# First attention of a five-layer network: the maximum is subtracted on GpSimd and the exponential is taken after the transposes

## The chip, the cores and the metric

The kernel runs on one core of a Trainium2 chip. A core has five engines that run side by side, each working through its own list of instructions in order: TensorE (matmuls and transposes; PE in the profile, with PEld for the load of the stationary operand), VectorE (DVE), ScalarE (ACT), GpSimd (POOL) and SyncE (SP), which issues the DMAs. An engine waits for another by a semaphore. SBUF is the memory on the chip, PSUM holds what TensorE writes, in 8 banks of 512 columns. The metric is the device time of one execution in microseconds. Before the change it is 531.5 us, the median of three runs (531.05 to 532.32).

## What is computed

Five layers follow one another on 1024 tokens of 128 channels: a neighbourhood attention (L0), an attention over selected regions with a 5x5 convolution at its side (L1), a banded attention (L2) with a mixture of experts, a full attention (L3) and a second mixture of experts. The change is in the first. Its reference, cut to what matters:

```
attn = einsum(q * scale, k_nb)              # 8 heads of 16 channels, 7x7 neighbours of each pixel
attn = attn + bias                          # a table by relative position
attn = softmax(attn.reshape(..., k * k), axis=-1)
out  = einsum(attn, v_nb)
out  = out @ proj_w.T + proj_b              # and the residual is added
```

The softmax is computed as exp(score - row maximum), and the sum over a row comes with the product with the values, through a column of ones beside each head's values.

## The kernel before

**Tiles and heads.** The 1024 tokens (a 32x32 image) are 8 tiles of 128, and each tile has 8 heads, so that there are 64 units, counted by `m` or `n` from 0 to 63. A unit is 128 queries (partitions) by the keys of 10 image rows (320 columns), or of 7 rows (224) in the first and the last tile. One loop variable `s` counts steps, and each engine's program has a loop over `s` in which it does what belongs to the step; nothing but the order in these loops and the semaphores sets the order of the work.

**The steps of a unit.** (1) TensorE: score matmul into bank `s % 4`, at step `s` (`first_attention`). It may run when unit `s - 4` has been read out of the bank (`n0_sr`). (2) VectorE, same step: one operation reads the bank, adds the table, negates, writes to `arena` in SBUF and gives the row's minimum, which is minus the maximum, in `nmx` (the profile shows it as CUSTOM_DVE_ANT_0 with a short DVE_READ_ACCUMULATOR2_ANT behind, L1690). (3) ScalarE, two steps later (`N0_EXP`): exponential in place in `arena`, scale -1 and bias `nmx` (L762). (4) TensorE, five steps after the score (`N0_T`): three transposes of 128 columns (two in the first and the last tile) into bank 4 or 5, in turn (L1076). They wait for the exponential and for bank `m % 2` to have been copied out. (5) The copy from the bank to `pT` in SBUF: ScalarE for odd `m` (L727), VectorE for even `m` (L1657). (6) TensorE, at step `m + 7` for every fourth unit: the product of four units with the values, 24 short matmuls (`ps<-pT,vaug` or `ps<-pT,tabs`, L933, x24 in a row of the profile), into bank 6 or 7.

**The output of a tile.** When both halves of a tile (8 heads) are done, five more pieces follow at set steps: ScalarE copies the bank to `vsb` (L738, `o_copy` and `output_steps`; step 15 + 8t of tile t), TensorE transposes that twice (L1047, step 16 + 8t), VectorE divides by the sums and writes `oK` (L1665, L1666, step 17 + 8t), TensorE transposes it back (L1056, 18 + 8t), ScalarE copies it to `oT` (L732, 19 + 8t), TensorE multiplies with the projection weights (`ps<-oT,first`, 20 + 8t), VectorE adds bias and residual (L1677, 21 + 8t). On TensorE the output pieces of a step stand ahead of its score matmul, and the score ahead of the transposes. On ScalarE a step's order is exponential, copy of an odd unit, output piece.

**GpSimd** makes the masked queries `qr` of a tile, in one operation of 1024 columns a tile (L537, `split_stacks`), into two buffers. Behind them in its queue stand small operations on the folded biases for the second attention, the low part of the convolution weights (L610, 3200 columns), a memset of the padded image (L613), the root for the group norm that follows the attention, and then the same `split_stacks` for the second attention.

**The rest of the core's work** around the stage: ahead of it TensorE makes the bias tables and the stacked projections, behind it come a group norm (VectorE, with TensorE and GpSimd in between) and the second attention's projections.

## Time and profile before

The rows that the prediction works with stand in a section of their own below. This table is the frame.

| | before |
|---|---|
| median of three runs | 531.5 us |
| the profiled execution, its time / its span | 531.02 us / 529.2 us |
| PE busy over the span | 473.0 us (89%) |
| VectorE (DVE) busy | 310.4 us (59%) |
| ScalarE (ACT) busy | 243.0 us (46%) |
| GpSimd (POOL) busy | 132.8 us (25%) |
| mean granted clock of TensorE | 0.958 |
| first attention, first score to last residual | 40.7 to 101.5 us |

A busy engine in such a table is one whose records cover the time. Matmul records overlap, since a matmul's end is modelled and the next one starts before it, so 89% does not mean that TensorE could not do more. The chain that ended last, followed back from the last instruction, lies on TensorE for 74% of the span and on VectorE for 15%; in the first attention it runs along TensorE, with a piece on VectorE in each tile around `oK`. What a change is worth is read from the starts of instructions in the timeline of one tile, and from what stands beside the idle times in square brackets.

### The profile page before, as it was taken

How to read it: one execution, taken by the hardware profiler on the slowest of the kernel's cores; microseconds unless marked ns; L12 is line 12 of the kernel's file. 1: busy time of each engine (PE TensorE's matmuls, PEld its weight loads, DVE VectorE, ACT ScalarE, POOL GpSimd, SP SyncE). 2: the span in 40 equal slices, each digit the busy share in tenths (PEclk: the TensorE clock that was granted, in tenths of full speed). 3: DMA queues.
4: the chain of work that ended last, by engine and by line, in shares of the span. 5: the costliest groups of instructions: out<-in, count | busy, mean ns of one | idle time of the engine just before them, and what ended most of it. 6: DMA issues, size and time to landing. Idle time of an engine off the chain costs nothing.

```text
span 529.2 us, 9904 instructions
## 1 busy us (share of the span) xinstructions
PE 473.0 (89%) x3723; PEld 355.1 (67%) x3723; DVE 310.4 (59%) x878; ACT 243.0 (46%) x473; POOL 132.8 (25%) x187
## 2 busy tenths in 40 slices
PE   4988999797899999996498799999999899979994
PEld 3376776433477777774287679999999544567973
DVE  3867878477966676846456753333314661467367
ACT  0857787364155655552074385555440223310630
POOL 7622218103412332321350411111200500021000
PEclk9999999889799999999699699999999999979998
DMA  7000000000000000008000001111111000000001
GB/s 292 9 2 2 1 2 1 1 2 1 1 1 1 2 0 2 3 1 317 1 2 2 20 1 40 41 41 41 41 40 43 20 0 0 1 0 1 2 1 40
DMA packets 4681, 13.49 MB, mean 25 GB/s; under 512 B 466, under 2 KB 1562, under 8 KB 4250
## 3 DMA queue, kind: packets, MB, share of 16 engines
q1 hardware_dynamic: 4634, 12.86, 6.9%
q8 instruction: 30, 0.49, 0.4%
q14 instruction: 17, 0.14, 0.1%
HBM read 12.34 MB, written 0.52 MB: 24 GB/s over the span
## 4 chain that ended last, share of the span: by engine, by line
PE 74%; DVE 15%; ACT 4%; issue 3%; POOL 2%; DMA 1%; DVEq 1%; POOLq 0%
PE ps L933 68%; PE ps L1076 3%; DVE tabs L1568 2%; PE ps L943 2%; DVE st L1552 1%; POOL rstd L463 1%; PE ps L1056 1%; DVE oK L1666 1%; DVE nmx L1786 1%; DMA xT<-in_xT_dram 1%; DVE arena L1690 1%; ACT arena L812 1%; DVE kr L1717 1%; PE ps L1047 1%; DVE st L1533 1%
## 5 line engine op out<-in xcount | busy, mean ns | idle before, releaser
L933 PE MATMUL ps<-kr,qr 128*128 128x512 f32 (+3 forms) x328 | 92.7, 399 | 6.4 <-DVE kr L1717 2.4
L933 PEld LDWEIGHTS ps<-kr,qr 128*128 128x128 f32 x328 | 60.9, 193 | 23.5 <-issue 6.6
L847 ACT ACTIVATE arena<-ps,first 128x512 f32<-128x512 f32 x64 | 42.6, 688 | 38.6 <-PE ps L933 38.5
L933 PEld LDWEIGHTS ps<-fw,arena 128*128 128x128 f32 x512 | 58.3, 192 | 0.6
L933 PE MATMUL ps<-fw,arena 128*128 128x128 f32 x512 | 58.3, 275 | 0.0
L799 ACT ACTIVATE pT<-ps 128x512 f32<-128x512 f32 x64 | 38.2, 597 | 39.6 <-PE ps L933 39.0
L1786 DVE TENSOR_REDUCE nmx<-ps 128x1 f32<-128x512 f32 x64 | 43.7, 685 | 21.4 <-PE ps L933 21.0
L1903 DVE SCALAR_TENSOR_TENSOR aK<-ps,cw,aK 128x128 f32<-128x128 f32 x64 | 18.0, 345 | 63.4 <-PE ps L933 63.4
L1690 DVE CUSTOM_DVE_ANT_0 arena<-ps,tabs 128x320 f32<-128x320 f32 (+1 forms) x64 | 28.8, 459 | 14.7 <-PE ps L933 14.7
L463 POOL TENSOR_TENSOR rstd<-ve,nhalf 128x4 f32<-128x4 f32 x14 | 14.2, 1014 | 92.3 <-DVE ve L1561 92.1
L933 PE MATMUL ps<-pT,tabs 128*32 128x128 f32 (+2 forms) x576 | 34.7, 293 | 0.7 <-ACT pT L799 0.7
L762 ACT ACTIVATE arena<-arena,nmx 128x320 f32<-128x320 f32 (+1 forms) x64 | 32.1, 532 | 1.9 <-DVE nmx L1690 1.9
L933 PE MATMUL ps<-kr 128*128 128x512 f32 x76 | 31.3, 499 | 1.0 <-ACT kr L910 1.0
L715 ACT ACTIVATE pT<-ps,lowbias,islow 128x512 fp32r<-128x512 f32 x32 | 24.8, 777 | 14.4 <-PE ps L933 12.3
L1076 PE MATMUL ps<-ident,arena 128*64 128x128 f32 (+2 forms) x176 | 30.3, 277 | 1.1 <-ACT arena L762 0.5
L556 POOL TENSOR_TENSOR tabs<-vaug,ones 128x151 f32<-128x151 f32 x32 | 14.5, 454 | 64.0 <-PE ps L933 36.2
L933 PE MATMUL ps<-first 128*128 128x256 f32 x98 | 27.4, 431 | 1.1 <-ACT arena L750 0.7
L537 POOL TENSOR_TENSOR qr<-fw,mask 128x1024 fp32r<-128x1024 f32 x8 | 15.2, 1894 | 41.6 <-PE ps L933 35.8
L933 PEld LDWEIGHTS ps<-kr 128*128 128x128 f32 x76 | 13.8, 187 | 15.7 <-issue 13.6
L933 PEld LDWEIGHTS ps<-first 128*128 128x128 f32 x98 | 20.4, 218 | 4.3 <-ACT arena L750 0.9
L943 PE MATMUL ps<-ident,tabs 128*128 128x128 f32 x48 | 9.6, 335 | 14.9 <-DVE tabs L1568 14.8
L933 PEld LDWEIGHTS ps<-pT,tabs 128*32 128x32 f32 (+2 forms) x576 | 18.1, 111 | 6.5 <-issue 1.8
(311 smaller groups left out, 948.8 us busy)
## 6 DMA issues: line engine op xcount, KB each, us to landing
fw<-in_m_w_dram SPq DMA_DIRECT2D x2, 2048.0 KB, 10.0
fw<-in_m_w_dram SPq DMA_DIRECT2D x16, 256.0 KB, 2.9
convw<-in_convw_dram SPq DMA_DIRECT2D x1, 1600.0 KB, 10.8
rows<-in_rows_dram SPq DMA_DIRECT2D x1, 584.0 KB, 6.5
xT<-in_xT_dram SPq DMA_DIRECT2D x1, 512.0 KB, 3.6
out_dram<-aK SPq DMA_DIRECT2D x2, 256.0 KB, 2.3
w<-in_w_dram SPq DMA_DIRECT2D x1, 448.0 KB, 7.4
late<-in_late_dram SPq DMA_DIRECT2D x1, 360.0 KB, 11.3
```

Source lines behind the costliest of these rows:

```text
L463: pool.tensor_tensor(dst, src, nhalf[:, 0:n], ALU.pow).then_inc(S(f"{name}_root"), 1)
L537: pool.tensor_tensor(dst.rearrange("p (g a) n -> p g a n", a=2), qst[:, :, P * t:P * t + P].unsqueeze(2).broadcast_to([P, 4, 2, P]), mask[ ...
L715: act.activation(pT[:, u % 4, :].bitcast(F32R), ps[:, u % 4, :], ACT.Identity, bias=lowbias[:, layer, a, k:k + 1], scale=islow[:, low:low ...
L762: act.activation(v, v, ACT.Exp, bias=nmx[:, t, h:h + 1], scale=-1.0).then_inc(S("n0_p"), 1)
L799: act.activation(pT[:, u % 8, :], ps[:, 4 + u % 2, :], ACT.Exp).then_inc(S("n1_p"), 1)
L847: act.activation(hid(e)[:, c // 2, HALF * (c % 2):HALF * (c % 2) + HALF], ps[:, c % 4, :], func, bias=col("L2_ffn_b1", FC * e + c // 2)).t ...
L933: return pe.matmul(dst, lhsT, rhs, start=start, stop=stop, skip_group_check=True)
L943: ins = pe.transpose(ps[0:rows, bank, cols * j:cols * j + cols], src, ident[0:cols, 0:cols])
L1076: ins = pe.transpose(ps[0:n, 4 + m % 2, P * j:P * j + P], arena_s(m // NH8)[:, m % NH8, P * j:P * j + n], ident[:, :])
L1690: dve.tensor_tensor_reduce(arena_s(t)[:, h, 0:w], ps[:, s % 4, 0:w], tab[:, h, :, :].rearrange("p l j -> p (l j)"), -1.0, FMAX, ALU.add, A ...
L1786: dve.tensor_reduce(nmx[:, s // NH8, s % NH8:s % NH8 + 1], ps[:, s % N1_S, :], AX.X, ALU.max, negate=True).then_inc(S("n1_nmx"), 1)
L1903: dve.scalar_tensor_tensor(acc[:, t, :], ps[:, 4 + 2 * (e % 2) + t // 4, P * (t % 4):P * (t % 4) + P], cw[:, t, e:e + 1], acc[:, t, :], AL ...
```

## The change

VectorE's operation no longer negates: it stores the score and gives the maximum (scale 1, maximum in place of minimum). GpSimd then turns each unit's scores in place into maximum minus score, by one tensor_scalar with two operations (times -1, plus `nmx`). TensorE transposes that instead of the exponentials. ScalarE reads the transposed bank and writes exp(-x) to `pT`, for every unit; it thereby takes the place of the exponential in `arena` and of both copies, its own and VectorE's. GpSimd makes the masked queries of a tile by two tensor_scalar operations of 512 columns, one for each column of the mask, instead of one tensor_tensor of 1024, and it does so between its subtractions: those of tile t + 1 stand ahead of unit 0 of tile t. Everything on GpSimd that stood behind the queries (the folded biases and so on) now stands behind the 64 subtractions, and of those the root for the group norm and the memset come ahead of the convolution weights instead of behind them. The value product of four units waits for one counter instead of for both kinds of copy. TensorE's own list of matmuls and transposes stays the same in number and order; VectorE loses its 32 copies and keeps the order of the rest.

```
@@ -39,7 +39,6 @@
 
 CONV_STEPS, CONV_COPY, CONV_TURN, CONV_ADD = ((4, 33), (38, 72)), (34, 73), (36, 75), (37, 76)
 CONV_PASSES = 3 * 25
-N0_ACT = 2
...
     "scores_ps": [("n0_s", HEADS), ("n1_s", HEADS), ("n2_s", T * NH4), ("n3_s", T)],
     "scores_read": [("n0_sr", HEADS), ("n2_sr", T * NH4)],
     "row_maxima": [("n1_nmx", HEADS), ("n3_nmx", T)],
...
+    "less_maximum": [("n0_less", HEADS)],
     "with_values_ps": [("n0_pv", HEADS // 4), ("n1_pv", HEADS // 4), ("n2_pv", T), ("n3_pv", 2 * T)],
     "output": [("n0_o", T), ("n1_o", T), ("n2_o", T)],
     "turned_output_ps": [("n0_ot", T), ("n1_ot", T), ("n2_ot", T)],
...
@@ -522,41 +502,59 @@
                 pool.memset(w3o[U:U + 1, P:P + 1], 1.0).then_inc(S("w3_sums"), 1)
                 pool.wait_ge(*at("w3_sums", 1))
 
-            def split_stacks(name):
+            def first_queries(t):
+
+                if t >= 2:
+                    pool.wait_ge(*at("n0_s", NH8 * (t - 1)))
+                for a in range(2):
+                    pool.tensor_scalar(qr[:, t % 2].rearrange("p (g a) n -> p g a n", a=2)[:, :, a, :],
+                                       qst[:, :, P * t:P * t + P], mask2[:, a:a + 1], 0.0,
+                                       ALU.mult, ALU.add).then_inc(S("n0_qm"), 1)
+
+            def first_attention_shifts():
+
+                pool.wait_ge(*at("n0_st", 16))
+                first_queries(0)
+                first_queries(1)
+                for n in range(HEADS):
+                    t, h = divmod(n, NH8)
+                    if h == 0 and 1 <= t < T - 1:
+                        first_queries(t + 1)
+                    v = arena_s(t)[:, h, 0:n0_w(t)]
+                    pool.wait_ge(*at("n0_sr", n + 1))
+                    pool.tensor_scalar(v, v, -1.0, nmx[:, t, h:h + 1], ALU.mult, ALU.add).then_inc(S("n0_less"), 1)
+
...
@@ -589,7 +587,7 @@
             pool.tensor_tensor(w_kv, w1[:, 1, :], w1[:, 2, :], ALU.add).then_inc(S("kv_fold"), 1)
             pool.wait_ge(*at("kv_fold", 2))
             link(pool.memset(kv_high[:, :].bitcast(F32), 0.0))
-            split_stacks("n0")
+            first_attention_shifts()
             pool.wait_ge(*at("fold_turned", 2))
             link(pool.tensor_tensor(b_fold[:, :, :], b_turned[:, :, :], vcols[:, 8:16].rearrange("p (a k) -> p a k", a=2),
...
@@ -606,17 +604,17 @@
             pool.wait_ge(*at("row_in", 16))
             pool.tensor_tensor(w_fold[:, 3, :], w_fold[:, 3, :], row("L1_conv_bv_a"), ALU.add).then_inc(S("bias_fold"), 1)
             pool.wait_ge(*at("bias_fold", 2))
-            pool.wait_ge(*at("conv_w_high", 1))
-            pool.tensor_tensor(convw_low[:, :, :], convw[:, :, :], convw_high[:, :, :].bitcast(F32),
-                               ALU.subtract).then_inc(S("conv_w_low"), 1)
+            root("g", 1, gv[:, :], grs[:, :], 1)
             pool.wait_ge(*at("n0_sr", HEADS))
             pool.memset(kvpad[:, :, :], 0.0).then_inc(S("kvpad_zero"), 1)
             pool.wait_ge(*at("kvpad_zero", 1))
             pool.memset(vaug1[:, :, U:U + 1], 1.0).then_inc(S("ones_cols"), 1)
             pool.wait_ge(*at("ones_cols", 2))
-            root("g", 1, gv[:, :], grs[:, :], 1)
-
-            split_stacks("n1")
+            pool.wait_ge(*at("conv_w_high", 1))
+            pool.tensor_tensor(convw_low[:, :, :], convw[:, :, :], convw_high[:, :, :].bitcast(F32),
+                               ALU.subtract).then_inc(S("conv_w_low"), 1)
+
+            second_queries()
             token_root("ln2", 0)
             pool.wait_ge(*at("k_gathered", KV * T))
...
@@ -754,15 +745,13 @@
 
 
             for s in range(HEADS + N0_V + 17):
-                n = s - N0_EXP
-                if 0 <= n < HEADS:
-                    t, h = divmod(n, NH8)
-                    act.wait_ge(*at("n0_sr", n + 1))
-                    v = arena_s(t)[:, h, 0:n0_w(t)]
-                    act.activation(v, v, ACT.Exp, bias=nmx[:, t, h:h + 1], scale=-1.0).then_inc(S("n0_p"), 1)
                 m = s - N0_T
-                if 0 <= m < HEADS and by_act(m, N0_ACT):
-                    evac_pT("n0", m, P * len(n0_tiles(m // NH8)))
+                if 0 <= m < HEADS:
+                    w = P * len(n0_tiles(m // NH8))
+                    act.wait_ge(*at("n0_pt", m + 1))
+                    if m >= 8:
+                        act.wait_ge(*at("n0_pv", (m - 8) // 4 + 1))
+                    act.activation(pT[:, m % 8, 0:w], ps[:, 4 + m % 2, 0:w], ACT.Exp, scale=-1.0).then_inc(S("n0_p"), 1)
                 output_steps("n0", s - N0_V)
 
 
...
@@ -1062,16 +1051,16 @@
                     if s < HEADS:
                         t, h = divmod(s, NH8)
                         if h == 0:
-                            pe.wait_ge(*at("n0_qm", t + 1))
+                            pe.wait_ge(*at("n0_qm", 2 * (t + 1)))
                         if s >= N0_S:
                             pe.wait_ge(*at("n0_sr", s - N0_S + 1))
                         k0, k1 = n0_keys(t)
                         mm(ps[:, s % N0_S, 0:k1 - k0], qr[:, t % 2, h, :], kr[:, h // 2, k0:k1]).then_inc(S("n0_s"), 1)
                     m = s - N0_T
                     if 0 <= m < HEADS:
-                        pe.wait_ge(*at("n0_p", m + 1))
+                        pe.wait_ge(*at("n0_less", m + 1))
                         if m >= 2:
-                            copied(pe, "n0", m - 2, N0_ACT)
+                            pe.wait_ge(*at("n0_p", m - 1))
                         for j, n in enumerate(n0_counts(m // NH8)):
                             ins = pe.transpose(ps[0:n, 4 + m % 2, P * j:P * j + P],
                                                arena_s(m // NH8)[:, m % NH8, P * j:P * j + n], ident[:, :])
@@ -1080,8 +1069,7 @@
                     if 0 <= m < HEADS and m % 4 == 3:
 
                         t, h = divmod(m - 3, NH8)
-                        for i in range(4):
-                            copied(pe, "n0", m - 3 + i, N0_ACT)
+                        pe.wait_ge(*at("n0_p", m + 1))
                         if h == 0 and t >= 2:
                             pe.wait_ge(*at("n0_add", t - 1))
                         vs = n0_values(t)
...
@@ -1688,11 +1669,8 @@
                     if t >= 3 and h == 0:
                         dve.wait_ge(*at("n0_pt", NH8 * (t - 2)))
                     dve.tensor_tensor_reduce(arena_s(t)[:, h, 0:w], ps[:, s % 4, 0:w],
-                                             tab[:, h, :, :].rearrange("p l j -> p (l j)"), -1.0, FMAX,
-                                             ALU.add, ALU.min, nmx[:, t, h:h + 1]).then_inc(S("n0_sr"), 1)
-                m = s - N0_T
-                if 0 <= m < HEADS and not by_act(m, N0_ACT):
-                    evac_pT("n0", m, P * len(n0_tiles(m // NH8)))
+                                             tab[:, h, :, :].rearrange("p l j -> p (l j)"), 1.0, -FMAX,
+                                             ALU.add, ALU.max, nmx[:, t, h:h + 1]).then_inc(S("n0_sr"), 1)
             dve.wait_ge(*at("n0_add", T))
```

`second_queries` is the rest of `split_stacks` for the second attention, unchanged in what it does.

On ScalarE the order changes. Before, in the middle of a tile (L762 is the exponential in `arena`, L727 the copy of an odd unit, L738 and L732 the two output copies):

```order
L727 ACTIVATE pT<-ps 128x384
L762 ACTIVATE arena<-arena,nmx 128x320
L738 ACTIVATE vsb<-ps 128x256
L762 ACTIVATE arena<-arena,nmx 128x320
L727 ACTIVATE pT<-ps 128x384
L762 ACTIVATE arena<-arena,nmx 128x320 x2
L727 ACTIVATE pT<-ps 128x384
L762 ACTIVATE arena<-arena,nmx 128x320
L732 ACTIVATE oT<-ps 128x128
```

Now, with what each waits for (L754 is the exponential of a bank, which waits for the transposes, `turned_p_ps`):

```order
L754 ACTIVATE pT<-ps 128x384 [waits with_values_ps,turned_p_ps] x4
L729 ACTIVATE vsb<-ps 128x256 [waits with_values_ps]
L754 ACTIVATE pT<-ps 128x384 [waits with_values_ps,turned_p_ps] x4
L723 ACTIVATE oT<-ps 128x128 [waits turned_output_ps]
L754 ACTIVATE pT<-ps 128x384 [waits with_values_ps,turned_p_ps] x4
```

The copies to `vsb` and `oT` stood behind an exponential in `arena` of a unit three steps further on, that waits for VectorE only; they now stand behind the exponential of the bank that TensorE has transposed in the same step.

On GpSimd, from the first masked queries on, before:

```order
L537 TENSOR_TENSOR qr<-fw,mask 128x1024 x8
L594 TENSOR_TENSOR b_fold<-b_turned,first 128x8
L597 MEMSET b_fold 32x4
L431 AFFINE_SELECT b_fold<-b_fold 32x4 x2
L602 TENSOR_SCALAR lowbias<-b_fold,islow 128x4 x2
L607 TENSOR_TENSOR arena<-arena,rows 128x128
L610 TENSOR_TENSOR convw_low<-convw,convw_high 128x3200
L613 MEMSET tabs 128x1296
```

Now (five more pairs of such rows in the middle):

```order
L510 TENSOR_SCALAR qr<-fw,mask 128x4x128 x4
L525 TENSOR_SCALAR arena<-arena,nmx 128x224 x8
L510 TENSOR_SCALAR qr<-fw,mask 128x4x128 x2
L525 TENSOR_SCALAR arena<-arena,nmx 128x320 x8
...
L525 TENSOR_SCALAR arena<-arena,nmx 128x224 x8
L592 TENSOR_TENSOR b_fold<-b_turned,first 128x8
...
L443 TENSOR_TENSOR grs<-gv,nhalf 128x1
L609 MEMSET tabs 128x1296
L611 MEMSET tabs 128x8
L614 TENSOR_TENSOR convw_low<-convw,convw_high 128x3200
```

The 64 subtractions (L525) are new, each on the way from a unit's scores to its transposes, and the 3200 columns of convolution weights moved from inside the attention to behind it.

## Rows read from the trace of the kernel before

**Rows 1.** Windows: length; busy (x) of PE, PEld, DVE, ACT, POOL; PEclk; DMA, GB/s.
```profile
57.30:64.80 7.50, 7.26 (x88) 5.33 (x86) 6.00 (x24) 5.94 (x15) 1.91 (x2) 1.00 0.01 2
99.00:100.00 1.00, 0.37 (x3) 0.14 (x3) 0.50 (x2) 0.00 (x0) 0.00 (x0) 1.00 0.00 0
103.00:104.00 1.00, 0.27 (x2) 0.27 (x2) 0.58 (x3) 0.00 (x0) 0.00 (x0) 0.50 0.00 0
```
**Rows 2.** Timeline of TensorE, one tile: start us, duration us, what, [idle before].
```profile
63.01 1.00 PE L933 MATMUL ps<-pT,vaug 128*32 128x128 f32 x24
63.94 0.42 PE L933 MATMUL ps<-kr,qr 128*128 128x320 f32 x1
64.19 0.49 PE L1076 MATMUL ps<-ident,arena 128*128 128x128 f32 x3
64.52 0.44 PE L1047 MATMUL ps<-ident,vsb 128*128 128x128 f32 x2
64.71 0.40 PE L933 MATMUL ps<-kr,qr 128*128 128x320 f32 x1
64.94 0.49 PE L1076 MATMUL ps<-ident,arena 128*128 128x128 f32 x3
...
66.27 0.33 PE L1056 MATMUL ps<-ident,oK 128*128 128x128 f32 x1 [0.24 <-DVE oK L1666]
...
67.00 1.00 PE L933 MATMUL ps<-pT,vaug 128*32 128x128 f32 x24
...
68.19 0.49 PE L1076 MATMUL ps<-ident,arena 128*128 128x128 f32 x3
68.51 0.39 PE L933 MATMUL ps<-oT,first 128*128 128x128 f32 x2
...
70.50 0.65 PE L933 MATMUL ps<-pT,vaug 128*32 128x128 f32 x16
```
**Rows 3.** Timeline of VectorE in the same tile.
```profile
64.39 0.49 DVE L1690 CUSTOM_DVE_ANT_0 arena<-ps,tabs 128x320 f32<-128x320 f32 x1 [0.58 <-PE ps L933]
...
65.28 0.48 DVE L1690 CUSTOM_DVE_ANT_0 arena<-ps,tabs 128x320 f32<-128x320 f32 x1
...
65.92 0.29 DVE L1666 TENSOR_TENSOR oK<-ps,rs 128x128 f32<-128x128 f32 x1
```
**Rows 4.** Timeline of ScalarE in the same tile.
```profile
64.08 0.38 ACT L738 ACTIVATE vsb<-ps 128x256 f32<-128x256 f32 x1
...
65.47 0.49 ACT L727 ACTIVATE pT<-ps 128x384 f32<-128x384 f32 x1 [0.56 <-PE ps L1076]
65.86 1.00 ACT L762 ACTIVATE arena<-arena,nmx 128x320 f32<-128x320 f32 x2
...
67.95 0.27 ACT L732 ACTIVATE oT<-ps 128x128 f32<-128x128 f32 x1
```
**Rows 5.** The page's costliest groups: ScalarE's exponential of a full bank, second attention.
```profile
L799 ACT ACTIVATE pT<-ps 128x512 f32<-128x512 f32 x64 | 38.2, 597 | 39.6 <-PE ps L933 39.0
```
**Rows 6.** Groups by line and form, GpSimd: xcount | busy us, mean ns | idle before.
```profile
L537 POOL TENSOR_TENSOR qr<-fw,mask 128x1024 fp32r<-128x1024 f32 x8 | 15.2, 1894 | 41.6 <-PE ps L933 35.8 <-DVE fw L1623 5.8
...
L610 POOL TENSOR_TENSOR convw_low<-convw,convw_high 128x3200 fp32r<-128x3200 f32 x1 | 7.0, 7035 | 0.1
...
L649 POOL TENSOR_SCALAR bT<-nT,first 128x1024 f32<-128x1024 f32 x4 | 4.8, 1192 | 3.1 <-ACT nT L698 3.1
...
L584 POOL TENSOR_SCALAR tabs<-ones,first 128x128 f32<-128x128 f32 x1 | 0.4, 377 | 0.1
```
**Rows 7.** Timeline, start of the attention, ScalarE and then TensorE.
```profile
41.62 1.97 ACT L762 ACTIVATE arena<-arena,nmx 128x224 f32<-128x224 f32 x5 [1.93 <-DVE nmx L1690]
...
47.37 0.52 PE L1076 MATMUL ps<-ident,arena 128*128 128x128 f32 x3 [0.29 <-DVE pT L1657]
```
**Rows 8.** Timeline of GpSimd behind the attention: first queries of the second attention.
```profile
126.68 1.89 POOL L537 TENSOR_TENSOR qr<-fw,mask2n 128x1024 fp32r<-128x1024 f32 x1 [21.01 <-DVE fw L1623]
```
**Rows 9.** Timeline of GpSimd while VectorE adds two tensors in SBUF, first expert layer.
```profile
301.05 2.23 POOL L649 TENSOR_SCALAR cT<-nT,first 128x1024 f32<-128x1024 f32 x1
```

77 lines of the change are left out of this document (27 added, 50 removed).

## The prediction, made before the changed kernel had run

> **What bounds the stage now.** I read the page first: the chain that ended last lies mostly on TensorE, and the first attention is 61 of its 529.2 us, so the question is what TensorE waits for inside one tile. The windows come second: in a tile (7.5 us) PE is busy 7.26 us, VectorE 6.00, ScalarE 5.94 and GpSimd 1.91, at full clock [rows 1]. No engine has much left except GpSimd. The third view is TensorE's timeline of one tile, read by starts [rows 2]. From value product to the second next it takes 70.50 - 63.01 = 7.49 us, and the pattern repeats from tile to tile. The reader should see that nearly everything follows at once: the vsb transposes come 0.33 us behind the start of the three transposes ahead of them (64.19, 64.52), and so does the projection (68.19, 68.51: 0.32). One large gap stands there: the oK transpose at 66.27, released by VectorE. Its way is: vsb transposes 64.52, score 64.71, VectorE's read of a score 65.28, then the division, oK at 65.92 + 0.29 = 66.21 [rows 2, 3]. So 1.75 us pass from the vsb transposes to the oK transpose. The stage is bound by TensorE's order, with one wait per tile on VectorE.
>
> **What the change removes.** VectorE loses 32 copies of about 0.5 us, 4 a tile. Only what TensorE waited for counts. In the oK way, the score that stands in front of the division is read 0.45 us after its matmul starts when VectorE is free (63.94 to 64.39), and was read 0.57 us after it behind a copy (64.71 to 65.28) [rows 2, 3]. That gives 0.12 us a tile. Between the projection and the next value product TensorE took 70.50 - 68.51 = 1.99 us [rows 2], in which I put 0.2 us down to waits on copies; this is an estimate from the gaps between matmul starts. ScalarE does one exponential per unit in place of one exponential and half a copy. It was not what TensorE waited for, so that relief by itself is worth nothing.
>
> **What it adds on ScalarE.** Here is the main term. ScalarE works in order, and the copy to vsb now stands behind the exponential of the bank that TensorE transposed in the same step; TensorE's very next instructions are the vsb transposes, which wait for that copy. So TensorE must wait for: transposes done, exponential, copy. The prices: from the first transpose's start to ScalarE's start on that bank 0.53 us (64.94 to 65.47), from there to ScalarE's next start 0.39 us (65.47 to 65.86), since an instruction that reads PSUM lets the next one begin before its 0.49 us are over; the copy 0.38 us; from its end to TensorE 0.06 us (64.46 to 64.52) [rows 2, 4]. An exponential of 512 columns from PSUM takes 0.597 us and a copy of 384 takes 0.49 [rows 4, 5]; the nearest row for the new exponential is the copy of the same shape, and I take 0.49 and the same 0.39 to the next start.
>
> I now walk through the tile from a value product at 0, with the distances of rows 2 where nothing changes. Transposes at 1.18. Exponential 1.71, vsb copy 2.10 to 2.48, vsb transposes 2.54 where it was 1.51: 1.03 us lost. Score 2.73, read by VectorE at 3.18, oK 0.64 us behind that (65.28 to 65.92) at 3.82 to 4.11, oK transpose 4.17, which is 1.63 behind the vsb transposes where it was 1.75: 0.12 won. Value product 0.73 later (66.27 to 67.00) at 4.90, transposes 1.19 later at 6.09. The copy to oT has the same detour: exponential 6.62, oT 7.01 to 7.28, projection 7.33, 1.24 behind the transposes where it was 0.32: 0.92 lost. Then 1.99 us less the 0.2, plus 0.1, because two banks in turn allow one transpose group per 0.53 + 0.49 + 0.05 = 1.07 us and at TensorE's own pace two groups come a little closer than that once a tile. The next value product comes at 9.22, against 7.49. That is **1.73 us more a tile**.
>
> The pair of detours occurs in 7 tiles, that is for output of tiles 0 to 6; that of tile 7 comes when no exponentials are left. In the last one the banks hold 256 columns, and I take 1.5 us. Sum: 6 x 1.73 + 1.5 = 11.9 us.
>
> The Trainium skill (ScalarE: Activation LUTs, Rules for kernel authors) budgets about 0.3 us for each activation with a pointer bias and 0.83 ns for each element. For 384 columns that estimate is 0.62 us, 0.13 more than the 0.49 I took; with it each of the 14 detours would be 0.13 longer and the total 1.8 us higher. The row of the 512-column exponential, 0.597 us where the page's figure gives 0.72, speaks against the longer one [rows 5].
>
> **What it adds on GpSimd.** No row shows this operation with 320 columns. A tensor_scalar with a pointer takes 0.377 us for 128 columns and 1.192 for 1024 [rows 6], so on the line between them 0.46 us for 224, 0.55 for 320 and 0.73 for the 512 of a mask. Below that I set nothing cheaper than the 128-column row, 0.38; above it the tensor_tensor of 1024 columns, 1.894 us or 1.85 ns a column [rows 6], which gives 0.59 for 320. A tile then needs 8 x 0.55 + 2 x 0.73 = 5.9 us of GpSimd in 9.22, so it keeps up. A unit has five steps from its score to its transposes, and four of them take at least 70.50 - 67.00 = 3.5 us [rows 2]; read, subtraction and, for unit 0 of a tile, both masks ahead need 0.45 + 0.5 + 0.55 + 1.46 = 3.0 us. Hidden, in every tile but the first. There the reads come fast and GpSimd falls in a row behind them: start about 41.65 [rows 7], eight subtractions of 0.46, two masks, one of 0.55, done at 47.3, when the transposes of unit 8 started at 47.37 before [rows 7]. With a gap of 0.07 between instructions it is 0.7 us later, with the upper price 1.7. I take 0.4 us.
>
> The convolution weights, 7.04 us [rows 6], move behind the attention, but GpSimd sat idle 21.01 us there until 126.68 [rows 8], so the 9 us of root, memset and weights fit. The score reads of VectorE have one input in PSUM and one in SBUF, and GpSimd's masks took 1.894 us beside them as elsewhere; I charge VectorE nothing. If that cover were gone, each 0.1 us on a read would cost at most 0.1 on the oK way, 0.7 in all.
>
> **Sum.** 531.0 (profiled execution) + 11.9 + 0.4 = 543.3. The median of the runs is 0.5 above the profiled execution, so I forecast 543.8 us.
>
> **Rivals.**
> *Faster: the copies find room and only the relief is left.* If ScalarE's exponential were through before TensorE asks for vsb and oT, the 0.12 and 0.2 a tile remain: 7 x 0.32 - 0.4 = 1.8 us, that is 529.7. For it: the oK wait of rows 2 is real and VectorE's 6.00 us of 7.5 shrink by a quarter. Against: it needs the detour, 1.36 us from transposes to vsb transposes, to fit into 0.33. It decides if that distance stays below about 0.4.
> *Half: only one detour bites,* because the stretched tile has taken up the other on a way I do not see: 531.5 + 7 x (1.03 - 0.32) + 0.4 = 536.9. For it: waits in one chain often overlap. Against: the two lie 4 us apart, each with tight TensorE work between.
> *GpSimd becomes the bound.* It needs a subtraction of (9.22 - 1.46) / 8 = 0.97 us. For it: a tensor_scalar of 1024 columns took 2.23 us instead of 1.19 while VectorE added two SBUF tensors [rows 9, 6], 1.87 times as long. At that factor a tile is 8 x 1.03 + 2.7 = 10.9 us, 3.4 over before, 7 x 3.4 = 24: 556. Against: the masks beside the score reads, 1.894 us [rows 6], are not stretched. The Trainium skill (GPSIMD Engine Reference, Key points) says GpSimd contends with VectorE instructions that have two SBUF inputs or run in a two-port mode; by that rule, with which both rows agree, the score reads are harmless.
> *The clock falls.* With TensorE waiting some 2 us in every 9.2 its clock could drop to 1.2 GHz, as it did behind the attention (0.50 at 103 us) [rows 1]. Some 6.4 us of work a tile would double: 7 x 6.4 + 12 = 57 us, about 588. Against: at 99 to 100 us PE was busy 0.37 of 1.00 us and still had 1.00. The Trainium skill (TensorE: Matmul & The Clock Gate, PE-mode transpose) states that transposes do not count as busy for the clock as matmuls do; by that rule this kernel, whose detours follow transposes, is the more exposed, and so this rival stands here.
>
> **How the numbers follow.** Forecast 0.80, half 0.06, faster 0.05, GpSimd 0.07, clock 0.02. Bounds of the forecast's own terms: GpSimd's start -0.4 to +1.3, the detours 14 x 0.15 either way, the exponential +1.8, which makes 541 to 547.5. To hold 8 in 10 I widen to 538 to 549. About 0.2% (1.1 us) is what a measurement can tell from no change; only the faster case lies below, and a cancellation of errors might end within. Faster 0.05, same 0.02, slower 0.93.
>
> **What the changed profile would show.** Right: PE's start of the vsb transposes about 1.35 us behind the transposes before, released by ScalarE's vsb; the same for the projection and oT; a tile of 9.2 us; VectorE down to some 4 us a tile; subtractions of 0.5 to 0.6 us; clock 1.00. Wrong: waits of PE on GpSimd's arena in the middle tiles, PE waits on oK longer than before, exponentials far from 0.49 us, score reads longer than 0.49 us, or time lost behind the attention.

## The result, and the profile after

The changed kernel took **552.25 us** (median of 4 runs, 547.54 to 552.38); beside it the kernel before took 531.66 us (4 runs, 531.05 to 532.32). The ratio is 1.034, with a 95% interval of 1.029 to 1.039. The forecast was 543.8 us, its range 538 to 549. The direction was right and the size was not: 12.3 us of loss were forecast (over the 531.5 us that it started from) and 20.6 came. The ratios in this document leave out runs that lie over 1.5% above the fastest of their kernel.

The profiled execution took 552.3 us, with a span of 550.5 us. From the page, the three groups that are new or changed, ScalarE's exponential of the bank, GpSimd's subtraction and VectorE's score read (columns as in [rows 6]):

```profile
L1671 DVE CUSTOM_DVE_ANT_0 arena<-ps,tabs 128x320 f32<-128x320 f32 (+1 forms) x64 | 28.4, 463 | 36.9 <-PE ps L922 36.8
L754 ACT ACTIVATE pT<-ps 128x384 f32<-128x384 f32 (+1 forms) x64 | 29.3, 464 | 38.3 <-PE ps L1065 38.1
L525 POOL TENSOR_SCALAR arena<-arena,nmx 128x320 f32<-128x320 f32 (+1 forms) x64 | 32.4, 517 | 32.5 <-DVE nmx L1671 31.3
```

The window over one tile, value product to second next, which answers to the first of [rows 1]:

```profile
65.57:74.96 9.39, 7.51 (x86) 5.33 (x85) 4.39 (x20) 4.34 (x10) 5.56 (x11) 1.00 0.01 2
```

A tile takes 9.39 us where it took 7.50, at the full 2.4 GHz. PE's busy time has hardly moved (7.26 to 7.51), so the rest is waiting. VectorE fell from 6.00 to 4.39, ScalarE from 5.94 to 4.34, GpSimd rose from 1.91 to 5.56. Where TensorE waits is in its timeline of that tile, against [rows 2]:

```profile
65.57 1.00 PE L922 MATMUL ps<-pT,vaug 128*32 128x128 f32 x24
...
66.75 0.49 PE L1065 MATMUL ps<-ident,arena 128*128 128x128 f32 x3
68.10 0.44 PE L1036 MATMUL ps<-ident,vsb 128*128 128x128 f32 x2 [0.86 <-ACT vsb L729]
...
69.72 0.33 PE L1045 MATMUL ps<-ident,oK 128*128 128x128 f32 x1 [0.23 <-DVE oK L1647]
...
70.45 1.00 PE L922 MATMUL ps<-pT,vaug 128*32 128x128 f32 x24
...
71.63 0.49 PE L1065 MATMUL ps<-ident,arena 128*128 128x128 f32 x3
72.87 0.49 PE L922 MATMUL ps<-oT,first 128*128 128x128 f32 x2 [0.75 <-ACT oT L723]
...
74.96 0.41 PE L922 MATMUL ps<-pT,vaug 128*32 128x128 f32 x5
```

The vsb transposes start 1.35 us behind the transposes ahead of them (before 0.33), and the projection 1.24 us (before 0.32). ScalarE's timeline shows what stands in between: the exponential of the bank, then the copy.

```profile
67.28 0.49 ACT L754 ACTIVATE pT<-ps 128x384 f32<-128x384 f32 x1 [1.11 <-PE ps L1065]
67.66 0.38 ACT L729 ACTIVATE vsb<-ps 128x256 f32<-128x256 f32 x1
...
72.16 0.49 ACT L754 ACTIVATE pT<-ps 128x384 f32<-128x384 f32 x1 [1.11 <-PE ps L1065]
72.55 0.27 ACT L723 ACTIVATE oT<-ps 128x128 f32<-128x128 f32 x1
```

ScalarE had been idle for 1.11 us each time. It is not short of time; its order makes the copy late. The waits of TensorE summed over the whole attention (total us, times, longest) say the same, and that GpSimd is hardly waited for:

```profile
PE ps L1036 <- ACT vsb L729: 6.4, 8, 0.9
PE ps L922 <- ACT oT L723: 5.5, 8, 0.7
PE ps L1045 <- DVE oK L1647: 2.1, 8, 0.6
PE ps L1065 <- POOL arena L525: 0.7, 2, 0.4
```

Now the length of the whole attention. In the timeline of the kernel before, TensorE's first score and VectorE's last residual:

```profile
40.68 0.68 PE L933 MATMUL ps<-kr,qr 128*128 128x224 f32 x4
...
101.18 0.35 DVE L1677 SCALAR_TENSOR_TENSOR xT<-ps,first,xT 128x128 f32<-128x128 f32 x1 [1.28 <-PE ps L933]
```

And the same two in the timeline of the changed kernel:

```profile
39.70 0.68 PE L922 MATMUL ps<-kr,qr 128*128 128x224 f32 x4
...
113.55 0.35 DVE L1658 SCALAR_TENSOR_TENSOR xT<-ps,first,xT 128x128 f32<-128x128 f32 x1 [1.73 <-PE ps L922]
```

From 60.50 us it went to 73.85, **13.35 us more**. A small part of this is TensorE's clock, which fell inside the attention, at 110.4 us. The changed kernel's windows (columns as in [rows 1]):

```profile
39.70:110.00 70.30, 56.08 (x630) 39.44 (x628) 32.73 (x149) 32.39 (x78) 42.02 (x83) 1.00 0.01 2
...
112.00:113.55 1.55, 1.18 (x4) 0.89 (x5) 0.00 (x0) 0.28 (x1) 0.00 (x0) 0.50 0.00 0
```

In the kernel before it fell at 102.6 us, behind the last residual. The attention also began 0.98 us earlier. This stands ahead of the attention's first instruction and differs between executions of one program: the products `ps<-first,nT` in front start at 31.00 us in one profile of the kernel before, at 30.21 in another (e8_before_again, below), and at 30.03 here. So the last residual came 12.37 us later, and 8.9 us of the difference in spans, 550.5 - 529.2 = 21.3, lie behind it. VectorE's normalisation is right there, two instructions, first in the kernel before:

```profile
105.70 1.00 DVE L1548 TENSOR_SCALAR nT<-xT,gm,grs 128x512 f32<-128x512 f32 x2 [0.75 <-POOL grs L463]
```

Then in the changed kernel, with GpSimd beside it:

```profile
118.08 1.93 DVE L1536 TENSOR_SCALAR nT<-xT,gm,grs 128x512 f32<-128x512 f32 x2 [0.75 <-POOL grs L443]
...
118.11 1.18 POOL L609 MEMSET tabs<- 128x1296 f32 x1
```

In the kernel before GpSimd was idle beside the pair [rows 8]. The 0.93 us more were not lost to the time, though. VectorE's next operation on the products of nT starts 8.77 us after the last residual in the kernel before (101.18 to 109.95) and 8.85 us after it here (113.55 to 122.40), while TensorE was back at full clock at 120.6 us here, 0.5 us after those products had begun, and in the kernel before only at 109.5, 2.5 us after they had. The large piece is far away, in the third attention. The kernel before there:

```profile
416.00:426.00 10.00, 9.91 (x38) 5.59 (x38) 4.73 (x7) 3.17 (x5) 3.76 (x4) 1.00 0.01 2
428.00:432.00 4.00, 4.00 (x16) 1.88 (x15) 2.74 (x3) 0.60 (x2) 0.00 (x0) 1.00 0.00 0
```

The changed kernel, 14 us later:

```profile
430.00:440.00 10.00, 9.96 (x39) 5.61 (x39) 4.75 (x6) 3.17 (x5) 3.76 (x4) 1.00 0.00 0
442.00:446.00 4.00, 4.00 (x6) 1.56 (x6) 1.47 (x2) 0.00 (x0) 0.00 (x0) 0.50 0.00 0
...
454.00:458.00 4.00, 4.00 (x8) 1.86 (x7) 1.23 (x1) 0.60 (x1) 0.00 (x0) 0.50 0.00 0
```

TensorE is busy without a gap, and its granted clock is 0.50 (1.2 GHz) for 17 us, from 441.5 to 458.6 us. The profile of before has 1.00 all through the same work. Nothing of the change is near.

### The profile page after: what moved, and what is told of

It is laid out like the page before. It is cut to its first block, busy times and chain, and to the rows that moved or that the text cites. A ratio compares the mean times of both kernels' runs of the same rounds, so it can differ in the third digit from the quotient of the medians.

```text
span 550.5 us, 9879 instructions
## 1 busy us (share of the span) xinstructions
PE 484.4 (88%) x3723; PEld 360.3 (65%) x3723; DVE 299.0 (54%) x846; ACT 230.4 (42%) x441; POOL 161.2 (29%) x259
## 4 chain that ended last, share of the span: by engine, by line
PE 74%; DVE 12%; ACT 4%; issue 4%; POOL 3%; DMA 1%; DVEq 1%; POOLq 0%; ACTq 0%
PE ps L922 67%; PE ps L1065 3%; DVE tabs L1556 2%; PE ps L932 2%; PE ps L1036 1%; DVE st L1540 1%; DVE oK L1647 1%; POOL arena L525 1%; PE ps L1045 1%; POOL rstd L443 1%; ACT vsb L729 1%; ACT arena L801 1%; DMA xT<-in_xT_dram 1%; DVE st L1521 1%; DVEq L1694 0%
## 5 line engine op out<-in xcount | busy, mean ns | idle before, releaser
L754 ACT ACTIVATE pT<-ps 128x384 f32<-128x384 f32 (+1 forms) x64 | 29.3, 464 | 38.3 <-PE ps L1065 38.1
L525 POOL TENSOR_SCALAR arena<-arena,nmx 128x320 f32<-128x320 f32 (+1 forms) x64 | 32.4, 517 | 32.5 <-DVE nmx L1671 31.3
L922 PE MATMUL ps<-kr 128*128 128x512 f32 x76 | 37.4, 582 | 1.0 <-ACT kr L899 1.0
L922 PE MATMUL ps<-first 128*128 128x256 f32 x98 | 29.8, 459 | 1.1 <-ACT arena L741 0.7
L922 PEld LDWEIGHTS ps<-kr 128*128 128x128 f32 x76 | 16.2, 220 | 19.4 <-issue 16.4
L922 PEld LDWEIGHTS ps<-first 128*128 128x128 f32 x98 | 22.0, 235 | 4.8 <-ACT arena L741 0.9
L922 PE MATMUL ps<-kv_high,convw_high 128*128 128x512 f32 x50 | 22.1, 442 | 0.0
```

The source lines that it names most:

```text
L525: pool.tensor_scalar(v, v, -1.0, nmx[:, t, h:h + 1], ALU.mult, ALU.add).then_inc(S("n0_less"), 1)
L754: act.activation(pT[:, m % 8, 0:w], ps[:, 4 + m % 2, 0:w], ACT.Exp, scale=-1.0).then_inc(S("n0_p"), 1)
L922: return pe.matmul(dst, lhsT, rhs, start=start, stop=stop, skip_group_check=True)
```

## The experiments

The theory after these readings: (a) the attention's loss is the two copies that stand behind an exponential; (b) the 0.93 us more of the normalisation come from GpSimd's memset beside it; (c) the rest is TensorE's clock. Rivals: the waits on the copies hide others (GpSimd's subtractions, VectorE), so removing them moves little; and the 17 us at half clock are a fixed consequence of the changed form.

**Copies first: both, or one.** ScalarE issues its output copies ahead of the step's exponential, as the kernel before had them. Everything else is the changed kernel.

```
             for s in range(HEADS + N0_V + 17):
+                output_steps("n0", s - N0_V)
                 m = s - N0_T
                 if 0 <= m < HEADS:
                     ...(exponential of the bank)
-                output_steps("n0", s - N0_V)
```

> Edit to the changed kernel: on ScalarE the copies to vsb and oT stand ahead of the exponential of their step instead of behind it. Theory (the detours through the exponential are the loss inside the attention): the vsb transposes follow the transposes ahead of them by 0.33 us again, the projection by 0.32 or a little more, a tile takes 7.4 us instead of 9.39, the attention ends 13 us earlier than in the changed kernel, and the time is 530 to 533 us if the granted clock behaves as in the kernel before. Rival 1 (GpSimd's subtraction on the way from scores to transposes, or VectorE beside it, is the loss): the tile stays above 9 us and the time near 552. Rival 2 (part of the loss, 6 to 8 us, is a clock drop in the third-from-last stage that has nothing to do with the order in the attention): the attention is short again but the time stays at 537 to 540.

Measured: 537.86 us (532.71 to 543.25), ratio 1.005 (1.001 to 1.010) against 533.09 us of the kernel before on that chip. TensorE's timeline of a tile:

```profile
62.28 1.00 PE L922 MATMUL ps<-pT,vaug 128*32 128x128 f32 x24
...
63.46 0.49 PE L1065 MATMUL ps<-ident,arena 128*128 128x128 f32 x3
63.79 0.43 PE L1036 MATMUL ps<-ident,vsb 128*128 128x128 f32 x2
...
67.32 0.49 PE L1065 MATMUL ps<-ident,arena 128*128 128x128 f32 x3
67.64 0.39 PE L922 MATMUL ps<-oT,first 128*128 128x128 f32 x2
...
69.63 1.00 PE L922 MATMUL ps<-pT,vaug 128*32 128x128 f32 x24
```

Both distances are back at 0.33 and 0.32, both waits are gone, and the tile takes 69.63 - 62.28 = 7.35 us, 0.14 less than before. First score to last residual is 59.56 us, 0.94 less than in the kernel before. So what the attention lost, and a little more, hangs on the order of two copies. With the copies ahead, the subtraction on GpSimd and the exponential from the bank cost nothing there. The time is still not under that of the kernel before: the profiled execution (533.44 us) had a mean clock of 0.943 where the first profile of the kernel before had 0.958, and its normalisation took 1.93 us. What of the 0.5% belongs to which is not shown.

The same with the vsb copy alone ahead:

> Edit to the changed kernel: only the copy to vsb stands ahead of the exponential of its step, the copy to oT stays behind. Theory: one detour of 1.03 us goes in each of 7 tiles and the other, 0.92 us, stays; a tile takes 8.3 to 8.4 us, the attention ends 7 to 8 us earlier than in the changed kernel; time 540 to 545 depending on the clock behind it. Rival (one detour covers the other, so that removing one of two gives nothing): tile stays at 9.4.

Measured: 547.14 us (545.52 to 548.06), ratio 1.026 (1.021 to 1.032). TensorE's timeline of a tile:

```profile
63.51 1.00 PE L923 MATMUL ps<-pT,vaug 128*32 128x128 f32 x24
...
69.79 0.49 PE L923 MATMUL ps<-oT,first 128*128 128x128 f32 x2 [0.75 <-ACT oT L723]
...
71.88 0.89 PE L923 MATMUL ps<-pT,vaug 128*32 128x128 f32 x20
```

A tile takes 71.88 - 63.51 = 8.37 us. From 9.39 to 8.37 to 7.35: each of the two detours costs **1.02 us a tile**, and they add up. All four runs are 7.5 to 10 us above the 538 us that the shorter attention gives, and the profiled one has 17 us at half clock in the third attention.

**The old form with stalls.** The kernel before, with extra ScalarE copies into memory that nobody reads, four ahead of vsb and four ahead of oT.

```
                     act.wait_ge(*at(f"{name}_pv", 2 * t + 2))
+                    for i in range(4):
+                        act.activation(<unread>, ps[:, 6 + t % 2, 0:2 * P], ACT.Copy)
                     act.activation(vsb...
                 act.wait_ge(*at(f"{name}_ot", t + 1))
+                for i in range(4):
+                    act.activation(<unread>, ps[0:rows, bank, 0:P], ACT.Copy)
                 act.activation(oT...
```

> Edit to the kernel before: ScalarE makes 4 more copies of the same bank ahead of each vsb copy and 4 more ahead of each oT copy, into memory that is not read, for the first attention alone. Nothing else of the change is in it. It should delay TensorE at the two places where the change does, by about 1.1 and 0.5 us a tile, 12 us over the attention. Theory A (what the changed kernel lost behind the attention, a lower granted clock for 17 us in the third attention, comes with the shift of the work in time alone): the time is 543 us plus a further 4 to 8 us in some or all executions, and the profile shows low clock somewhere between 440 and 460 us. Theory B (it comes from something in the changed kernel itself): 543 to 544 us, with full clock in the third attention as in the kernel before.

Measured: 546.44 us (545.35 to 546.87 and one of 553.97), ratio 1.023 (1.016 to 1.030). A tile takes 8.99 us. In it the vsb transposes start 1.42 us behind the transposes ahead of them and the projection 0.75, where it was 0.33 and 0.32: 1.52 us together, and the tile is 1.50 longer. A late ScalarE copy is paid in full, in the old form of the work too.

**GpSimd beside the normalisation.** The memset moved ahead of the root. GpSimd then is idle 8.17 us, does the root, and goes straight into the subtraction on the convolution weights.

```
-            root("g", 1, gv[:, :], grs[:, :], 1)
             pool.wait_ge(*at("n0_sr", HEADS))
             pool.memset(kvpad[:, :, :], 0.0)...
             ...
+            root("g", 1, gv[:, :], grs[:, :], 1)
             pool.wait_ge(*at("conv_w_high", 1))
             pool.tensor_tensor(convw_low[:, :, :], convw[:, :, :], ...
```

> Edit to the changed kernel: GpSimd's memset of the padded image comes ahead of the root of the group norm instead of behind it, so that it runs while GpSimd would be idle. Theory (the memset held up VectorE's normalise, which took 1.93 us in place of 1.00): the two normalise operations take 1.00 us together again, and the next stage starts 0.9 us earlier; the time falls by 0 to 1 us. Rival (the 1.93 us come from something else, such as the clock or the convolution weights): they stay at 1.93.

Measured: 556.06 us (555.21 to 556.31 and one of 564.07), ratio 1.041 (1.034 to 1.049): slower than the changed kernel, which I had not thought of. (Its profile has full clock from 430 to 468 us; the stretch in the third attention is not in it.) VectorE's timeline, and GpSimd's:

```profile
119.36 7.70 DVE L1536 TENSOR_SCALAR nT<-xT,gm,grs 128x512 f32<-128x512 f32 x2 [0.76 <-POOL grs L443]
...
119.40 6.92 POOL L614 TENSOR_TENSOR convw_low<-convw,convw_high 128x3200 fp32r<-128x3200 f32 x1
```

The two normalising instructions took 7.70 us, and were done 0.74 us after GpSimd's 6.92 us. So VectorE got nowhere for the whole of GpSimd's instruction, and the profile shows that time as busy and not as a wait. In the changed kernel the memset happened to lie between root and subtraction, so that only the first normalising instruction was held, beside the memset of 1.18 us (1.48 us in place of 0.54), and the second came before the long subtraction. The Trainium skill (SBUF — State Buffer, SBUF: two separate sides) says that VectorE in a two-port mode and GpSimd share one pair of ports, that whichever starts first gets it for the whole instruction, and that the other fully blocks. The trace agrees that one blocks the other, with 7.70 us for 1.00. It does not bear out the part on who starts first: by the records VectorE started at 119.36 and GpSimd 0.04 us behind it, and VectorE was the one held.

The counter-test holds the memset, and what follows on GpSimd, until the normalised rows are written:

```
             root("g", 1, gv[:, :], grs[:, :], 1)
-            pool.wait_ge(*at("n0_sr", HEADS))
+            pool.wait_ge(*at("g1_norm", 2))
             pool.memset(kvpad[:, :, :], 0.0)...
```

> The changed kernel, with only one edit: GpSimd waits for the normalised rows before its memset. If the long normalisation (1.93 us instead of 1.00, and 7.24 us for one recorded instruction in e3_memset_first) comes from GpSimd's instruction beside it, it takes 1.00 us here, and the next products start 0.9 us earlier relative to the end of the attention; the median is 551 to 552. If the length of that instruction has another cause, it stays at 1.93 us. Rival: the three waits that follow on the convolution weights are now late, and the second attention starts 1 us later.

VectorE's timeline:

```profile
118.73 1.00 DVE L1536 TENSOR_SCALAR nT<-xT,gm,grs 128x512 f32<-128x512 f32 x2 [0.76 <-POOL grs L443]
```

Back at 1.00 us. With e3_memset_first this shows the cause, the normalisation being longer or shorter with the GpSimd instruction beside it. The time is not better: 554.13 us (552.31 to 554.48), where 551 to 552 had been expected. The first products on nT come 5.83 us after the last residual where they came 6.57 after it, but TensorE was at half clock until 123 us here and until 120.6 in the changed kernel's profile, so they ran slower and the gain was given back by 123 us. VectorE's operation on them starts 8.78 us after the last residual, against 8.85 in the changed kernel. Time won in front of a half-clock stretch is worth less if the stretch does not end earlier with it.

**Is the half clock in the third attention a property of the changed kernel?** First, the same two programs again.

> The changed kernel again, for a second profile of the same program. If the 17 us at half clock in the third attention belong to this kernel's arrangement (where the work of the attention ends relative to the rest), they stand in this profile again, and the time is near 552. If the place of the half-clock stretches is set by something outside the program in each execution, they stand elsewhere here, and the runs spread between 545 and 556 with the mean clock that each was granted.

Measured: 549.57 us over 6 runs, of which three at 551.7 to 552.3 and three at 544.8 to 547.4. The profiled one is 544.77 us, span 543.0. Its windows:

```profile
430.00:440.00 10.00, 9.99 (x39) 5.66 (x39) 4.78 (x6) 3.17 (x5) 3.76 (x4) 1.00 0.00 0
442.00:446.00 4.00, 4.00 (x16) 1.88 (x15) 2.65 (x3) 0.71 (x2) 0.00 (x0) 1.00 0.00 0
```

This is the same program, and its timeline is the same to within 0.1 us up to 440 us: the products on kr start at 435.73 in the first profile and 435.70 here. Then one execution falls to half clock and the other doesn't. Everything after is 7.5 us apart, and so are the spans (550.5 and 543.0). So the stretch costs **7.5 us**, and the same program has it in one execution and not in the next.

> The kernel before again, for a second profile. If the half-clock stretches are the same in each execution, their starts stand within 3.5 us of those of the first profile (102.7, 133.4, 252.9, 293.8 and 467.9 us) and the span is within 1 us of 529.2. If they move from execution to execution, some stretch is longer or elsewhere and the span differs by as much as that stretch costs: the same program gave 529.99 to 535.6 us in the last comparison, with mean clocks from 0.962 to 0.940.

Measured: 535.83 us, span 534.1, against 529.2 in the first profile. Its mean granted clock is 0.940 against 0.958. Since the clock is 1.00 or 0.50, that is 2 x 0.060 x 534.1 = 64 us at half clock against 44, in stretches that in part lie elsewhere, and none in the third attention. Over all comparisons 49 of the 58 runs of the kernel before lay between 529.95 and 537.4 us, mostly the longer the lower the clock (0.962 at 529.95, 0.958 at 531, 0.940 at 535.5). One took 540.2 us, and eight took 541.7 to 542.7, with a clock of 0.924 to 0.928. By 2 x (1 - 0.928) x 541 = 78 us these had at least 14 us more at half clock than the 64 here, and they are 6 to 7 us longer: as much as a stretch like the one in the third attention. None of them was profiled, so where it lay is not shown. A median of few runs is good to some 2 us here, less well than the 0.2% that the prediction named.

Does a shift in time bring the stretch? TensorE gets more products that keep it busy ahead of the attention; the rest is the kernel before.

```
             pe.wait_ge(*at("fold_made", 1))
-            warm(7, 3)
+            warm(69, 3)
```

> The kernel before, with 62 more products of TensorE that keep it busy ahead of the first attention (some 13.3 us at full clock); the attention itself is unchanged. Everything behind it lies as late as in the changed kernel, without a stall in the attention. If a shift of the rest is what brings the half clock into the third attention, the times are 544 to 546 in some runs and 551 to 553 in most. If it takes the stalls within the attention or the other engines' new work, they are 542 to 547 as the shift alone gives, with the mean clock of the kernel before.

Measured: 560.12 us (558.0 to 561.33). The shift was 28 us and not 13.3: each product is two instructions in the trace, and I had taken the price of one. All six times are the kernel before's plus 28, within its own spread, and the profile has no such stretch.

> The kernel before, with two extra copies ahead of each of the two ScalarE copies of a tile in place of four, so the rest of the program comes some 6 to 8 us later than in the kernel before, where e2_vsb_first had it (that one's profile has 17 us at half clock in the third attention). If that stretch belongs to where the work lies in time, its runs fall into two groups some 7 us apart (near 539 and near 546), as those of the changed kernel do (544.8 to 547.5 and 552), and the profile of a slow one has the stretch. If it belongs to GpSimd's and ScalarE's other work in the changed kernels, the runs lie at 537 to 541 with no such stretch.

Measured: 539.06 us (538.90 to 540.15). The attention ended 7.5 us later, and 531.7 + 7.5 = 539.2. The profile has no such stretch, and the other three times lie below that of the profiled run.

Four more kernels at the distances where it had been seen (27 and 12 more products on the kernel before, 7 more on the changed one, and stalls of four and three copies):

> The kernel before with 27 more products that keep TensorE busy ahead of the first attention. e11_late_start's 62 cost 28 us (0.45 each), so the rest comes 12.2 us later, where the changed kernel has it. The shift alone gives 544 us. If the place in time brings the half clock into the third attention, most runs lie at 551 to 552 as the changed kernel's do; if stalls in the attention or the changed form do, all lie at 543 to 548.

> The kernel before with 12 more such products: a shift of 5.4 us, as in e2_vsb_first, whose four runs lay at 545.5 to 548 with the stretch in its profile. The shift alone gives 537 us. If the place in time decides, most runs lie at 544 to 545; if the changed form or stalls do, at 536 to 542.

> The changed kernel with 7 more such products: the rest comes 3.2 us later than in the changed kernel. Without the stretch it gives 548 to 551 us, with it 555 to 556. If the changed form itself brings the stretch, most runs lie at 555 to 556 and the profile has it; if the place in time does, fewer or none.

> The kernel before with four extra copies ahead of the one and three ahead of the other ScalarE copy of a tile, so that the attention ends some 12.5 us later, by stalls inside it as in the changed kernel, with the old form of the work. By the stalls alone 544 us. If stalls of this size in the attention bring the stretch, most runs lie at 551 to 552; if not, at 543 to 548, as with e4_before_stalled (545.4 to 546.9).

Measured, in single runs: shifted by 12 us 542.7, 544.3, 544.5, 546.1; shifted by 5 us 536.9, 538.7, 539.9, 548.1; the changed kernel shifted 549.1, 551.2, 556.2, 557.6; stalled 544.3, 545.3, 546.1, 552.3, 554.6. The profile of the stalled one, which is the run of 552.3, has the stretch at the same place, in a kernel whose attention has the old form:

```profile
442.00:446.00 4.00, 4.00 (x6) 1.63 (x6) 1.51 (x2) 0.00 (x0) 0.00 (x0) 0.50 0.00 0
```

So the changed form isn't needed for it. How often it comes seems to depend on the program all the same. Judged by the times, the changed kernel had it in 6 of 10 runs, and with its relatives that keep a detour (e2_vsb_first, e3_memset_first, e7_after_held, e14_after_shift3) in 17 of 26; stalled ones of the old form in 3 of 13 (e4_before_stalled, e10_half_stalled, e15_stalled_4_3); merely shifted ones in 1 of 14 at most; the kernel before itself in 8 of 58, if its runs of 542 us are of this kind. What sets that share stays open. The place in time alone doesn't: shifted by 12 us, as the changed kernel is, none of four had it.

**A better kernel.** While reading the tile I saw that the oK wait of [rows 2] can go: VectorE's division may stand one step earlier, before the score read in front of it. Done alone, on the kernel before:

```
-                t, r = divmod(s - N0_V - O_NORM, NH8)
+                t, r = divmod(s - N0_V - O_NORM + 1, NH8)
```

> The kernel before, with only VectorE's division one step earlier, the edit that e5_gathered has beside its others. In e5_gathered a full tile of the attention took 7.03 us where e1_copies_first took 7.36 and the kernel before 7.49. If the 0.33 us come from the division and are there without GpSimd's subtraction too, a tile takes 7.1 to 7.2 us here and the attention ends 2 to 2.5 us earlier than in the kernel before; the lowest times of its runs are 527 to 529. Rival: the earlier division only pays where the copies stand ahead of the exponential; then a tile takes 7.4 us or more and the time stays that of the kernel before.

Measured: 530.21 us (528.24 to 530.83, and one of 538.56), ratio 0.995 (0.992 to 0.998). A tile takes 7.08 us, 0.41 less. The run of 538.56 is the profiled one, and it has the half clock in the third attention:

```profile
432.00:436.00 4.00, 4.00 (x12) 1.72 (x11) 1.22 (x1) 1.87 (x2) 0.00 (x0) 0.50 0.00 0
```

The changed kernel with all three mendings, copies first, memset held and early division:

> The changed kernel with both copies ahead of the exponential, with VectorE's division one step earlier, and with GpSimd's memset and its 7.2 us subtraction for the convolution weights held until the normalised rows are written. If the copies explain the loss in the attention and the port explains the long normalisation, the last residual of the attention stands 1.5 to 3 us earlier after the attention's first score than in the kernel before, the two normalising instructions take 1.00 us instead of 1.93, and the median comes out 0.9 to 2 us under that of e1_copies_first, near 532 to 535. Rival: the earlier division makes VectorE late with the scores; then the attention is no shorter than in e1_copies_first and the time is 537 or more.

Measured: 533.33 us (527.54 to 539.95), ratio 0.996 (0.991 to 1.001). A tile takes 7.03 us and the normalisation 1.00. Five of its twelve runs lie at 527.5 to 532, the lowest 2.4 us below the lowest of the kernel before beside it (529.95), the others at 533 to 540 with a lower mean clock. Against the early division alone it is no gain that these runs show.

## Why the prediction was wrong, point by point

**Right: what TensorE would wait for, and each detour.** From the value product at 0 the steps came as follows, predicted and measured: vsb transposes 2.54 and 2.53, second value product 4.90 and 4.88, transposes 6.09 and 6.06, projection 7.33 and 7.30. The exponential took the 0.49 us of the copy's row [rows 4], with 0.53 us to its start and 0.38 to 0.39 to the next. The dearer price by the Trainium skill (ScalarE: Activation LUTs, Rules for kernel authors), 0.62 us, was rightly not in the sum: the trace has 0.49. That price is for an activation with a pointer bias, and the new exponential, like that of [rows 5], passes no bias, so the prediction had put the wrong case beside it.

**Mis-sized: "Then 1.99 us less the 0.2, plus 0.1".** From projection to next value product the trace has 2.09 us where the sum had 1.89. The estimate of 0.2 us won from copies did not come; e1_copies_first shows a relief of 0.14 us a tile in all, where 0.32 was put. The tile took 9.39 instead of 9.22, that is 1.90 more than before and not 1.73. Over the four whole tiles between residuals this makes 7.64 us instead of 6.9; the ends of the attention took 5.7 more where 5.4 was put, start included. Together 13.35 against 12.3. Of the 5.7, 0.7 are the clock: between the last two residuals 4.79 us passed here, with the half clock from 110.4 us on, and 4.10 in e14_after_shift3, whose clock stayed at 1.00 to the end of the attention (4.06 in the kernel before). There the attention took 73.15 us from first score to last residual, 12.65 more than before, all at full clock. So the terms of the attention together were near; the two that were off, the tile (0.7 us too little over four tiles) and the start below, in part cancel.

**Wrong in sign: GpSimd's start.** The transposes of unit 8 started 46.13 - 39.70 = 6.43 us after the first score, where they started 6.69 before [rows 7]. I charged 0.4 us and 0.3 were won. The prices of GpSimd's instructions were close: 0.457 for 224 columns, 0.536 for 320 and 0.694 for a mask, against 0.46, 0.55 and 0.73.

**Wrong: "so the 9 us of root, memset and weights fit".** They fit in time, and the first queries of the second attention indeed started only with VectorE's release (GpSimd idle 11.83 us ahead of them, [rows 8]). But I looked only at who waits for GpSimd, and not at which VectorE instruction runs beside it. The normalisation took 1.93 us instead of 1.00. The rule that I cited for the score reads would have told it, had I gone through every moved instruction. As e3_memset_first shows, the price of this place was up to 6.7 us, and the order of two instructions decided it. Here the 0.93 us were given back at once, as the rows on the result show, so this step did not make the forecast miss.

**The step that failed most: nothing was set down for TensorE's clock behind the attention.** The sum ended with the attention, and the only clock rival lay inside it, where the clock stayed at 1.00 up to the last 3.5 us. The prediction did list "time lost behind the attention" among the signs of being wrong, but set down no price for it. Yet the profiled execution had a mean clock of 0.938, 2 x 0.062 x 550.5 = 68 us at half clock against 44, and one stretch of 17 us cost 7.5 us. An execution of the same program without it had 543.0 us of span and 544.77 us of time, 1 us off the forecast. That this is so close is in part luck: the attention started 0.98 us earlier, which nobody forecast, against 1.05 us more inside it, and some 1.4 us more came behind it. The profile showed that half-clock stretches exist, but not that they come and go between executions; one profile can't. The range was narrow for that: the runs of the changed kernel spread over 7.5 us. Its bounds were also added up too low: 543.8 + 1.3 + 14 x 0.15 + 1.8 is 549.0 and not 547.5, so that the stated 549 had no room left beyond its own terms.

**The account of the profiled execution:** start -0.98, attention +13.35, third attention +7.5, which is 19.9 of the 21.3 us between the spans. At 122.4 us the changed kernel is 12.45 us late, the longer normalisation included, and ahead of the third attention, at 432 us, 13.95. What brought these 1.5 us is open; the half-clock stretches between the two points lie differently in the two profiles.

**The rivals.** "GpSimd becomes the bound" fell: 0.7 us of waits in two places. "Half" fell with e2_vsb_first, which shows the two detours add. "Faster" needed the copies ahead of the exponential: e1_copies_first has its attention, 0.94 us shorter than before, though not its time. "The clock falls" did not come as it was put: with its waits in every tile TensorE kept 1.00 up to 110 us. The clock fell behind, and in the third attention while TensorE had no waits at all.

## What to carry to other kernels

When work moves between engines, look at what stands in the receiving engine's queue between the two halves of another engine's wait. ScalarE was busy less than half of the time, and still cost 13 us, because a 0.38 us copy stood behind an exponential that waited for the very engine that waited for the copy. Issue first what the bound engine asks for next. For every GpSimd instruction that moves, list the VectorE instructions that will run beside it, not only those who wait for it. And where a kernel leans on TensorE, take several runs and more than one profile of the same program before a difference of 1% is read as the program's.

## What the runs showed of the hardware

- VectorE's 128x512 SBUF-to-SBUF normalising pair: 1.00 us alone, 1.93 beside a 1.18 us GpSimd memset, 7.70 beside a 6.92 us GpSimd tensor_tensor. GpSimd's side hardly changed (the tensor_tensor 7.04 us in [rows 6]). VectorE's score reads from PSUM stayed at 0.49 us beside GpSimd's subtractions.
- TensorE's granted clock fell to 0.50 for 17 us while the engine was busy 4.00 of every 4.00 us, and had been busy 9.96 of the 10 us before. In another execution of the same program, equal to within 0.1 us up to there, it stayed at 1.00. The Trainium skill (TensorE: Matmul & The Clock Gate, What's actually happening) names an idle engine as what is held at half clock; these rows differ, and they decide.
- A ScalarE exponential of 384 columns from PSUM took 0.49 us, as long as a plain copy of the shape, and the next instruction started 0.38 to 0.39 us after it.
